# A Mamba decoder layer with cross-attention and router: B and C broadcast in six loads, weights issued behind x, and filling matmuls ahead of three sums

**Profiler page.** The page is one execution under the profiler, slowest core; times in us unless marked ns, Lnnn a source line. Parts: engine busy times, 40 slices in busy tenths (PEclk is TensorE's granted clock), DMA queues, the critical chain, the costliest instruction groups (busy, mean ns, idle before and its releaser), DMA issues.

```text
span 178.7 us, 3081 instructions; the slowest of 8 cores (171.7 to 178.7 us)
## 1 busy us (share of the span) xinstructions
PE 158.3 (89%) x1084; PEld 131.2 (73%) x1084; DVE 131.1 (73%) x182; ACT 115.4 (65%) x367; POOL 101.4 (57%) x69
## 2 busy tenths in 40 slices
PE   6789999999994399999797997998999888799982
PEld 6779999999994299999686993574556553457771
DVE  0335564643475956999999999999999999605663
ACT  2055333334699619999999999999999851212140
POOL 1000202102171992997998959999999899940000
PEclk9999999999999755999999999999999999999997
DMA  4999999997029999999999895974000000000003
GB/s 99 272 330 322 340 336 339 302 296 285 7 70 274 339 338 376 339 224 212 197 221 219 262 294 212 308 275 151 0 16 29 0 0 4 0 0 0 0 0 103
DMA packets 9690, 33.02 MB, mean 185 GB/s; under 512 B 1444, under 2 KB 1924, under 8 KB 9483
## 3 DMA queue, kind: packets, MB, share of 16 engines
q1 hardware_dynamic: 9292, 32.50, 59.8%
q10 hardware_dynamic: 384, 0.33, 0.8%
HBM read 32.36 MB, written 0.47 MB: 184 GB/s over the span
## 4 chain that ended last, share of the span: by engine, by line
PE 40%; DVE 21%; ACT 16%; issue 10%; POOL 8%; DMA 4%; SPq 0%; DVEq 0%; POOLq 0%; ACTq 0%
PE decay L579 16%; ACT decay L472 11%; DVE h L870 9%; PE shared L579 5%; POOL h L376 5%; PE y L562 4%; DMA rows<-x 4%; POOL drv L361 3%; DVE drv L858 3%; PE shared L653 3%; PE decay L738 3%; PE y L590 2%; PE y L749 1%; PE shared L607 1%; DVE decay L870 1%
## 5 line engine op out<-in xcount | busy, mean ns | idle before, releaser
L472 ACT ACTIVATE decay<-dt,a_neg 128x111 f32<-128x111 f32 x256 | 73.1, 339 | 2.0 <-DVE h L870 1.9
L376 POOL TENSOR_TENSOR h<-h,bc_all 128x896 f32<-128x896 f32 x31 | 64.4, 2091 | 6.6 <-DVE h L870 6.6
L870 DVE TENSOR_TENSOR_SCAN h<-decay,drv 128x896 f32<-128x896 f32 x31 | 62.1, 2012 | 4.4 <-ACT decay L472 4.3
L562 PE MATMUL y<-ident,h 128*112 128x128 f32 x240 | 31.4, 283 | 2.8 <-POOL h L376 2.8
L579 PE MATMUL shared<-xnT,wr 128*128 128x112 f32 x256 | 32.2, 283 | 0.3 <-DVE dt L826 0.3
L562 PEld LDWEIGHTS y<-ident,h 128*112 128x112 f32 x240 | 28.1, 139 | 5.7 <-POOL h L376 4.1
L579 PEld LDWEIGHTS shared<-xnT,wr 128*128 128x128 f32 x256 | 31.2, 200 | 0.6 <-DVE dt L826 0.6
L653 PE MATMUL shared<-wr,v 128*112 128x512 f32 x64 | 29.5, 594 | 2.2 <-DVE v L913 1.2
L579 PE MATMUL decay<-xnT,wr 128*128 128x112 f32 x256 | 28.8, 275 | 0.0
L579 PEld LDWEIGHTS decay<-xnT,wr 128*128 128x128 f32 x256 | 28.7, 192 | 0.0
L858 DVE TENSOR_TENSOR drv<-u,bc_all 128x896 f32<-128x896 f32 x23 | 24.6, 1072 | 2.2 <-DMA bc_all<-bc_rows 2.0
(11 more groups left out here) (134 smaller groups left out, 142.2 us busy)
## 6 DMA issues: line engine op xcount, KB each, us to landing
wr<-w_in SPq DMA_DIRECT2D x32, 512.0 KB, 13.5
wr<-w_out SPq DMA_DIRECT2D x16, 512.0 KB, 15.5
kv<-ctx SPq DMA_DIRECT2D x1, 1500.0 KB
kT<-ctx_t SPq DMA_DIRECT2D x1, 1500.0 KB, 31.2
bc_all<-bc_rows SPq DMA_DIRECT2D x3, 448.0 KB, 7.0
wx<-w_x SPq DMA_DIRECT2D x1, 768.0 KB, 16.2
wdt<-w_dt SPq DMA_DIRECT2D x1, 520.0 KB
rows<-x SPq DMA_DIRECT2D x2, 224.0 KB, 6.1
```

The source lines that it names most:

```text
L376: pool.tensor_tensor(hc, hc, by_state(q, 1), ALU.mult).then_inc(hc_done, 1)
L472: ins = act.activation(decay[q % DECAYS][:, r, 1:L], dt[:, tile, 1:L], ACT.Exp, scale=a_neg[:, tile, n:n + 1])
L562: return pe.matmul(o, lhsT=i, rhs=ident[0:k, 0:k], start=start, stop=stop, is_transpose=True)
L870: dve.tensor_tensor_scan(states, D[q % DECAYS][:, 0:RUNS * L], drv[:, q % DRIVES, :, :].rearrange("p r t -> p (r t)"), 0.0, ALU.mult, ALU. ...
```

**Starting point.**

| | us |
|---|---|
| time, median of 3 runs | 180.51 (180.09 to 183.46) |
| the profiled execution: time, span of its slowest core (5) | 180.76, 178.7 |
| spans of cores 0 to 7 | 172.0, 178.1, 176.3, 172.7, 171.7, 178.7, 176.0, 176.3 |
| mean granted clock of cores 0 to 7 | 0.982, 0.980, 0.976, 0.982, 0.981, 0.965, 0.980, 0.970 |
| busy: TensorE, VectorE, ScalarE, GpSimd | 158.3, 131.1, 115.4, 101.4 |
| x tiles on TensorE, from the chain that ended last: start, length | 11.14, 28.59 |
| scans of units 0 and 4 on core 5, start | 50.26, 68.43 |
| scan of unit 0 on core 4, start | 48.63 |
| states of unit 1 times C on core 5, start | 60.15 |
| x load: issue to landing, median of 2 (224 KB each) | 6.1 |
| B and C loads: issue to landing, median of 3 (448 KB each) | 7.0 |
| store of 224 KB at the end, issue to landing | 2.2 |

**Computes.**

```python
x = x + attn(layernorm(x))      # the block below; then cross-attention, then the router mix
proj = hidden @ W_in.T
x, gate = proj[..., :2048], proj[..., 2048:]
x = silu(conv_b + sum over j of conv_w[:, j] * xpad[:, j:j + L, :])
ssm = x @ W_x.T
ts, B, C = rms(ssm[..., :64]), rms(ssm[..., 64:80]), rms(ssm[..., 80:96])
dt = softplus(ts @ W_dt.T + b_dt)
state = state * exp(dt[..., None] * A) + (dt * x)[..., None] * B[:, None, :]   # for each t
y = einsum('bdn,bn->bd', state, C)
y = (y + x * D) * silu(gate)
return y @ W_out.T
# then: x + softmax(ln(x) @ ctx.T) @ ctx, and x + (x_n * w_sum + w_dense @ expert_bias) with the top 8 of 64
```

**Change tried.** B and C are laid out apart (all B, then all C), and their broadcast goes in six loads of 224 KB in place of three of 448 KB, in the order C of unit 1, B of 2, B of 3, C of 2, C of 3, B of 1 (B of 1 is used from unit 5 on; unit 1 itself has its own copy). GpSimd makes the drive of unit 3 behind the states of unit 1, not ahead of them. SyncE waits until x has landed before it issues the first weights; the constants are issued by it behind the first weight tile, the means behind the third. Two loads over 65 and 125 partitions are cut at 64 and at 112. TensorE runs 3, 4 and 4 matmuls of the identity with 64 columns, whose result nobody reads, ahead of the sums of units 0, 1 and 2.

```diff
@@ -23,6 +23,7 @@
 HALF = H // 2
 SSM = R + 2 * NS
 SC = SK // 3
+EVEN = SC // 16 * 16
 LN_EPS, RMS_EPS = 1e-5, 1e-6
 LOG_EXP = "natural_log_exp_and_others"
 
@@ -68,9 +69,14 @@
 BC_AT = 20
 
 
+B, C = range(2)
+BC_LOADS = [(C, 1), (B, 2), (B, 3), (C, 2), (C, 3), (B, 1)]
+
+
 GATE_TILES = {0: [4], 4: [5], 5: [6, 7], 6: [8, 9], 9: [10, 11], 11: [12], 13: [13], 14: [14], 15: [15]}
 DT_PE = {0: 1, 4: 2, 7: 3, 13: 4}
 OUT_TILES = {17: [0, 1], 18: [2], 19: [3], 21: [4], 23: [5, 6, 7], 25: [8], 26: [9], 28: [10, 11], 31: [12]}
+FILL_PE = {2: 3, 3: 4, 4: 4}
 BACK_PE = {6: 0, 9.5: 1, 13: 2, 17.5: 3, 22.5: 4, 25.5: 5, 30: 6}
 LATE_SUMS = [3, 6, 7, 8, 10, 12, 14, 15, 16, 18, 19, 22, 23, 26, 28, 29, 30, 31]
 SOFT_ACT = {0.5: 1, 3: 2, 8.5: 3, 13.5: 4}
@@ -78,7 +84,7 @@
 GATE_ACT = {1.5: 0, 7: 1, 11.5: 2, 16: 3}
 ROWS_ACT = {5: 0, 10: 1, 13.5: 2, 17.5: 3, 21: 4, 25.5: 5, 29.5: 6}
 
-POOL_DRIVES = {0: 3, 4: 7, 8: 11, 12: 15, 15: 19, 20: 23, 23: 27, 28: 31}
+POOL_DRIVES = {1: 3, 4: 7, 8: 11, 12: 15, 15: 19, 20: 23, 23: 27, 28: 31}
 BY_POOL = sorted([1, *POOL_DRIVES.values()])
 KMEAN_ACT = {19: 0, 21.5: 1, 24: 2}
 STEP_DVE = {2: 1, 6: 2, 12: 3, 16.5: 4}
@@ -94,7 +100,7 @@
 
 
 def decoder_layer(nc, x, ctx, ctx_t, w_in, w_out, w_x, w_dt, consts, means, w_router, b_router, e_bias, out):
-    bc_rows = nc.dram_tensor("bc_rows", (NS, 2 * L), F32, kind="Internal").ap()
+    bc_rows = nc.dram_tensor("bc_rows", (2 * NS, L), F32, kind="Internal").ap()
     kmean_row = nc.dram_tensor("kmean_row", (SK,), F32, kind="Internal").ap()
     with ExitStack() as stack:
         def sb(name, shape):
@@ -124,7 +130,7 @@
         ssm_rs = sb("ssm_rs", [SSM, 2, L])
         ts = sb("ts", [R + 1, L])
         bc = sb("bc", [SSM, L])
-        bc_all = sb("bc_all", [P, NS, 2, L])
+        bc_all = sb("bc_all", [P, 2, NS, L])
         b1 = sb("b1", [P, NU, L])
         soft = sb("soft", [P, 3, W])
         gate = sb("gate", [P, 3, W])
@@ -202,7 +208,7 @@
         ms_log, ms_rs, ts_ready, bc_ready = sem("ms_log"), sem("ms_rs"), sem("ts_ready"), sem("bc_ready")
         b1_full, b1_copied = sem("b1_full"), sem("b1_copied")
         bc_full, bc_copied, bc_stored = sem("bc_full"), sem("bc_copied"), sem("bc_stored")
-        bc_in = [sem(f"bc_in{c}") for c in range(1, UPS)]
+        bc_in = [sem(f"{which}{c}_in") for which, c in (("bc"[which], c) for which, c in BC_LOADS)]
         z_full, z_abs, z_exp, z_log = sem("z_full"), sem("z_abs"), sem("z_exp"), sem("z_log")
         dt_ready, u_ready = sem("dt_ready"), sem("u_ready")
         g_exp, g_log, g_sig, sg_ready = sem("g_exp"), sem("g_log"), sem("g_sig"), sem("sg_ready")
@@ -244,8 +250,8 @@
 
             n0 = run_of(q, 0)[1]
             if q < LAST:
-                return bc_all[:, n0:n0 + NU, s, :].unsqueeze(2).to_broadcast([P, NU, ST, L])
-            return bc_all[:, n0:n0 + RUNS, s, :]
+                return bc_all[:, s, n0:n0 + NU, :].unsqueeze(2).to_broadcast([P, NU, ST, L])
+            return bc_all[:, s, n0:n0 + RUNS, :]
 
         def by_tile(q, pair):
 
@@ -287,22 +293,32 @@
 
             sp.dma_start(half(rows, 0), half(x, 0)).then_inc(x_in[0], 16)
             sp.dma_start(half(rows, 1), half(x, 1)).then_inc(x_in[1], 16)
+            sp.wait_ge(x_in[0], 16)
+            sp.wait_ge(x_in[1], 16)
             for n in range(len(USES)):
                 load_tile(n)
+                if n == 0:
+                    sp.dma_start(cst[:, :], consts).then_inc(const_in, 16)
+                if n == 2:
+                    sp.dma_start(mean_w[:, :], means).then_inc(mean_in, 16)
                 if n == NI - 1:
                     sp.dma_start(wx[:, :, :], w_x).then_inc(wx_in, 16)
                 if n == NI - 1:
-                    sp.dma_start(wdt[:, :], w_dt).then_inc(wdt_in, 16)
+                    sp.dma_start(wdt[0:R, :], w_dt[0:R, :]).then_inc(wdt_in, 16)
+                    sp.dma_start(wdt[R:R + 1, :], w_dt[R:R + 1, :]).then_inc(wdt_in, 16)
                 if n == BC_AT:
                     sp.wait_ge(bc_ready, 1)
-                    sp.dma_start(bc_rows.rearrange("n (s t) -> (n s) t", s=2), bc[R:SSM, :]).then_inc(bc_stored, 16)
+                    sp.dma_start(bc_rows, bc[R:SSM, :]).then_inc(bc_stored, 16)
                     sp.wait_ge(bc_stored, 16)
-                    for c in range(1, UPS):
-                        part = bc_rows[c * NU:(c + 1) * NU, :].rearrange("n f -> (n f)")
-                        sp.dma_start(bc_all[:, c * NU:(c + 1) * NU, :, :].rearrange("p n s t -> p (n s t)"),
-                                     part.partition_broadcast(P)).then_inc(bc_in[c - 1], 16)
+                    for k, (which, c) in enumerate(BC_LOADS):
+                        first = which * NS + c * NU
+                        part = bc_rows[first:first + NU, :].rearrange("n t -> (n t)")
+                        sp.dma_start(bc_all[:, which, c * NU:(c + 1) * NU, :].rearrange("p n t -> p (n t)"),
+                                     part.partition_broadcast(P)).then_inc(bc_in[k], 16)
                 if n == CONTEXT_AT:
-                    sp.dma_start(kv[:, :, :], ctx.rearrange("(c p) n -> p c n", p=SC)).then_inc(kv_in, 16)
+                    keys = ctx.rearrange("(c p) n -> p c n", p=SC)
+                    for a, b in ((0, EVEN), (EVEN, SC)):
+                        sp.dma_start(kv[a:b, :, :], keys[a:b, :, :]).then_inc(kv_in, 16)
                     sp.dma_start(kT[:, :, :], ctx_t).then_inc(kT_in, 16)
                     sp.dma_start(rw[:, :, :], w_router).then_inc(rw_in, 16)
                     sp.dma_start(rb[:, :], b_router[0, :].partition_broadcast(P)).then_inc(rw_in, 16)
@@ -353,7 +369,7 @@
                 if q == 1:
                     pool.wait_ge(b1_copied, 1)
                 elif q < UPS:
-                    pool.wait_ge(bc_in[q - 1], 16)
+                    pool.wait_ge(bc_in[BC_LOADS.index((B, q))], 16)
                 pool.wait_ge(pool_input, at + 1)
                 if q >= DRIVES:
                     pool.wait_ge(scan_done, q - DRIVES + 1)
@@ -370,7 +386,7 @@
                 if q == 0:
                     pool.wait_ge(bc_copied, 2)
                 elif q < UPS:
-                    pool.wait_ge(bc_in[q - 1], 16)
+                    pool.wait_ge(bc_in[BC_LOADS.index((C, q))], 16)
                 pool.wait_ge(scan_done, q + 1)
                 hc = shaped(q, h[:, q % STATES, :, :])
                 pool.tensor_tensor(hc, hc, by_state(q, 1), ALU.mult).then_inc(hc_done, 1)
@@ -402,8 +418,6 @@
                     act.copy(xnT[:, a:b, :], XNT[k][p][:, 0:(b - a) * L]
                              .rearrange("p (k t) -> p k t", k=b - a)).then_inc(xT_ready, 1)
 
-            act.dma_start(cst[:, :], consts).then_inc(const_in, 16)
-            act.dma_start(mean_w[:, :], means).then_inc(mean_in, 16)
             act.preload_act_table_set(LOG_EXP)
             act.wait_ge(setup, 3)
             norm_scale(0)
@@ -459,7 +473,7 @@
 
             def bc_copy(s):
                 act.wait_ge(bc_full, s + 1)
-                act.copy(bc_all[:, 0:NU, s, :], YB[:, 0:NU * L].rearrange("p (n t) -> p n t", n=NU)).then_inc(bc_copied, 1)
+                act.copy(bc_all[:, s, 0:NU, :], YB[:, 0:NU * L].rearrange("p (n t) -> p n t", n=NU)).then_inc(bc_copied, 1)
 
             def decays(q, parts):
 
@@ -489,7 +503,7 @@
 
             def context_mean(c):
                 if c == 0:
-                    act.wait_ge(kv_in, 16)
+                    act.wait_ge(kv_in, 32)
                     act.wait_ge(dt_ready, len(DT_PARTS))
                 else:
                     act.wait_ge(kmean_ready, c)
@@ -611,7 +625,7 @@
             def broadcast(s, first, o):
 
                 for n in range(NU):
-                    row = R + 2 * (first + n) + s
+                    row = R + s * NS + first + n
                     last = pe.matmul(o[:, n * L:(n + 1) * L], lhsT=ident[0:SSM, row:row + 1].to_broadcast([SSM, P]),
                                      rhs=bc[:, :], start=True, stop=True)
                 return last
@@ -664,6 +678,11 @@
                     last = pe.matmul(OUT[1][:, 0:E], lhsT=ones[:, :].to_broadcast([P, P]), rhs=rw[:, k, :],
                                      start=(k == 0), stop=(k == NK - 1))
                 last.then_inc(wsum_full, 1)
+
+            def fill(count):
+
+                for _ in range(count):
+                    pe.matmul(M[0][:, W:W + HALF // 8], lhsT=ident[:, :], rhs=ident[:, 0:HALF // 8], start=True, stop=True)
 
             def keep_warm(count, o):
 
@@ -691,7 +710,7 @@
             pe.matmul(M[0][0:SSM, 0:L], lhsT=mean_w[:, :], rhs=ssm_sq[:, :], start=True, stop=True).then_inc(mean_full, 1)
             gate_tile(0, range(6, 8))
             gate_tile(1, range(0, 3))
-            pe.wait_ge(wdt_in, 16)
+            pe.wait_ge(wdt_in, 32)
             pe.wait_ge(ones_ready, 2)
             pe.wait_ge(ts_ready, 1)
             dt_tiles(0)
@@ -709,6 +728,8 @@
                     dt_tiles(DT_PE[q])
                 if q == 0:
```

(11 more changed lines are left out.)

**After the run.** The edit saved 1.4% of the run time.

| | before | after |
|---|---|---|
| time, median of 12 runs, us | 181.01 (180.09 to 183.46) | 178.44 (177.75 to 179.86) |
| ratio | | 0.9863, 95% interval 0.9842 to 0.9884 |
| profiled execution, us: time, span of the slowest core | 180.76, 178.7 (core 5) | 178.41, 176.4 (core 0) |
| spans of the eight cores | 171.7 to 178.7 | 173.6 to 176.4 |

The kernel became 2.5 us faster, a little over a third of the 6.7 us that were forecast (180.5 to 173.8). The slowest core gained and the fastest core (171.7 before, 173.6 after) lost. Some executions of these kernels are disturbed; the ratios in this document leave them out, so a median beside a ratio can lie a little off it.

What follows compares the result with a forecast made beforehand. The prediction took late x, then late B and C with GpSimd's order and a low TensorE clock, to bound the kernel. It summed 180.5 - 2.0 (front) - 4.7 (first scans) = 173.8 us, range 170.8 to 177.6.

Steps and rivals of the forecast that it cites:

- its two terms: Forecast savings: 2.0 us before the first projection from earlier x, 4.7 us in the stage of the first scans.
- the new front: Start of the kernel: weights issued behind x let the first projection start at 8 to 8.5 us; 2.0 us taken.
- The step that failed: Front: x in at 4.5 to 5 us, projections from 8 to 8.5, weights issued some 3 us later still keeping up.
- just keep up: Projections: a 512 KB weight tile loads in about 1.6 us at 320 GB/s, against 1.79 us of TensorE.
- The term that held: Scans of units 0 to 4: C of unit 1 first and the drive behind the states save 4.7 of 5.2 us.
- The part of the fills: Middle stage: eleven fills, about 0.25 us each and mostly in idle time, keep the clock; no separate saving given.
- The other side: Projections starve for weights held behind x, and another core with contended B and C loads sets the time: 178 to 181 us.
- The chance of 0.12: Whole kernel: chance given to a time within 2% of before, beside 0.85 for faster and 0.03 for slower.

**Why the prediction was wrong by 4.6 us.**

The forecast was 173.8 us (170.8 to 177.6) and the time is 178.44. One of its two terms had the wrong sign, and the other held. The 2.5 us that the kernel did gain are the 4.6 us that the slowest core won in the stage of the first scans, where the loads of B and C were cut and GpSimd's work reordered, less the 2.1 us that it lost in the front, the part up to the input of the step sizes.

**Main cause of the miss: holding the weights until x had landed cost about 2 us, where the new front was forecast to give 2.0.** With only the two waits for x taken out, the changed kernel took 176.82 us, 0.9741 of the time before (0.9662 to 0.9820), against 0.9863 (0.9842 to 0.9884) with them, which is 2.2 us by the ratios and 1.6 by the medians; put alone into the kernel before, the same two waits took it to 1.0091 (1.0037 to 1.0146), 1.6 us.

**The step that failed.** The prediction said that x would be in at 4.5 to 5 us (it came earlier still: its statistics start at 4.06 on the slowest core), that the first projection would start at 8 to 8.5 us (8.83 there, 8.19 to 9.95 on all), and that the weights would "just keep up", since a tile takes 1.6 us to load and 1.79 us to multiply. That compares two rates and leaves out the head start. Before, the first weights were issued at 1.65 us and the first projection ran at 10.97, a lead of over 9 us in which the DMA engines filled slots; then 16 tiles ran in 28.59 us without one wait. After, the weights are issued at 4.56 and used at 8.83. In the first 16 us 0.67 MB less arrives, 2.0 us' worth; DMA runs without a gap from 8 to 40 us, and the delay is still there at the end: the first gate tile lands at 44.6, and the input of the step sizes is ready at 47.13 us against 45.07. The front got 2.06 us longer on the slowest core, and the sum is off by 2.0 + 2.06 = 4.1 of the 4.6 us. The rest is 0.5 us: 0.1 in the stage of the first scans, 0.2 behind it, and 0.2 because the sum began with 180.5 us while the execution that was profiled took 180.76.

**Not all of the front's loss is the two waits.** In one profiled execution of each kernel, the input of the step sizes was ready, on the mean of the eight cores, at 44.1 us before and 45.8 after the change; with the two waits taken out it was 44.8, and with the constants also back at the start of ScalarE's queue 44.2. So by this measure the waits make 1.0 of the 1.7 us and moving the constants 0.6, though the times of the last two kernels (ratios 0.9741 and 0.9766) do not tell them apart.

**No value of an early x was seen.** With no waits for x and the constants moved out of ScalarE's queue, the first half of x was usable at 3.4 to 4.9 us; with both as before, at 4.1 to 6.6 us. The two kernels took 176.82 and 177.43 us, ratios 0.9741 and 0.9766 with overlapping intervals (0.9662 to 0.9820 and 0.9685 to 0.9847), which leave room for one or two microseconds either way. Two floors stand behind x: TensorE's own warm-up matmuls at the start run from 1.59 to 7.80 us on core 0 of the kernel without the two waits, ahead of the transposes, so x ready before that waits; and the weight stream, which sets the end of the front as soon as the projections start earlier. So of the two limits of the front, x and bytes, the prediction removed one and priced the other as if it had slack.

**The term that held.** For the stage from the first of the 32 scans (unit 0) to the fifth (unit 4) the prediction took 4.7 us, from 18.17 us on the slowest core toward the 12.95 of the luckiest. It went to 13.59 us, 4.6 us less, and to 13.58 to 13.60 on all eight cores. No engine waits for B or C there any more. With the front of the kernel before and this middle alone the time was 177.43 us, ratio 0.9766 (0.9685 to 0.9847). That it is not 12.95 is the new order of GpSimd's work: with the old one lucky cores had 12.97 us and the worst 15.13. The stage is not free of the loads in every case: with the waits for x taken out, one core waited 1.04 us for a load of B and took 14.20 us. What lies behind did shift along (110.3 us before, 110.5 after).

**The part of the fills was wrong, though it entered no term.** The prediction counted on the eleven extra matmuls to keep TensorE's clock. In the changed kernel they do, at 1.00 on all cores from 55 to 70 us, but it is worth nothing there: without them the granted clock fell to 0.64 and 0.68 in two windows of one core and the scans stood as far apart as before, at a ratio of 0.9858 (0.9764 to 0.9953) against 0.9863. Added alone to the kernel before they made it slower, 1.0058 (1.0014 to 1.0103), and on two cores of that profile the clock still fell to 0.50. In the profile before, the slow clock followed TensorE's wait for late states and added to its cost: on the slowest core the sum of unit 1 and the product for the step sizes took 1.96 and 1.89 us at 0.50, against 1.04 and 1.15 after the change, and unit 4 needs that product. That makes an estimated 1.7 us of the stage's 18.2, which went when the states came early enough. With the fills added to the kernel before, a core whose load was 3.9 us late and whose clock was kept there took 16.8 us for the stage, against 18.4 before on a core with the same wait, one execution each.

**The other side.** The prediction named starved projections, together with a core whose late B and C loads still set the time, as the way to lose, at 178 to 181 us. The first half came, at a price of about 2 us, and the second did not; the time lies at the lower end of what was named there. The chance of 0.12 given to a change within 2% was far too small: one row, the wait-free 28.59 us of projections behind a start at 10.97, showed that the weights had a lead, and none showed how long it had to be.

**Still open.** With the two waits taken out and x early, the input of the step sizes came at 43.5 to 46.1 us; with x late and the constants at the start, at 42.6 to 45.2. Why the weight stream ends no earlier in the first was not tried. Nor was it found where the extra microsecond of the fills in the kernel before goes.

**What to carry to other kernels.**

A consumer that is slower than its loads needs a lead all the same: here a load stream held back by 2.9 us (4.56 against 1.65) ended a stretch in which DMA never idled 2.1 us late, although a tile loads in 1.6 us and is used in 1.79, so count bytes to the last tile, not microseconds to the first. Where eight cores race and the slowest is the time, look at the spread over the cores; an order of work that waits for nothing uncertain can beat one that is faster on most cores. And before filling matmuls are added against a slow TensorE clock, look which instructions run slowly and whether anything waits for them: here a low clock added some 1.6 us behind a late load, but the late load was the thing to remove, and with it gone the fills bought nothing.

**What the runs showed of the hardware.**

x landed late on some cores before because of what shared the DMA engines with it. With the constants (176 KB) and means (36 KB) issued by ScalarE at the start, the two x loads took 3.7 to 6.2 us each from issue to landing, by core (6.0 on the slowest core); with these moved behind the first weights and nothing else different, 2.8 to 4.3 us (2.8 on the slowest), even though the weights still followed right behind x. A second issuing engine brought no second path. The Trainium skill says so too, on the page "DMA: Bandwidth & Descriptors", under "Rules for kernel authors": transfers issued by different engines run on the same 16 DMA engines and interleave, which only saves issue time. The trace agrees, with 2.8 against 6.0 us.

The store at the end was no measure of the load of x: the one store of 224 KB landed in 2.2 us, the two loads of x, 224 KB each with no other load beside them on their core, in 2.7 to 3.3 us by core.
